# Row score tiles in pairs of neighbouring PSUM banks, one VectorE maximum for both

## The chip, the cores and the metric

The kernel runs on the 8 cores of one Trainium2 chip, each with its own sequence of the batch; no core talks to another. The metric is the device time in microseconds of the slowest core. The program is the same on all cores and so is its order.

## The reference, cut to what matters

One transformer block with adaptive layer norm, for x of 8 x 512 x 128: a norm modulated by six vectors made from c, attention with 16 heads of 8 dimensions (rotated queries and keys, GELU on both), a second norm, and a mixture of 16 experts, of which 8 are chosen by token, with one shared expert.

```
h = layernorm(x) * (1 + ca) + sa
q, k = gelu(rope(h @ wqr + bqr)), gelu(rope(h @ wkr + bkr))      # 16 heads of 8
scores = q k^T * 8**-0.5, causal; attn = softmax(scores)
x = x + ga * ((attn @ v) @ wo + bo)
h = layernorm(x) * (1 + cb) + sb
x = x + gb * (sum over chosen experts of w_down(silu(w_gate h) * (w_up h)) + shared expert)
```

The softmax needs the maximum of every row of scores (per query and head, over the keys). This is the part that the change touches.

## The kernel before, in words

A core holds 512 queries in 4 blocks of 128. The attention is done in two halves of 256 queries (h = 0, 1) and in 4 quads of heads (g = 0 to 3), each quad with 4 heads, called lanes. For each half and quad, in this order:

- "row" steps: TensorE multiplies one block of 128 queries with the keys of one or more heads into one PSUM bank (L843) and adds the causal mask with a second matmul (L845). VectorE takes the maximum along the keys of each head (L638) into mx. Half 0 has 3 row tiles in a quad: tile 0 is query block 0, 4 heads x 128 keys; tiles 1 and 2 are query block 1, 2 heads x 256 keys each. Half 1 has 8: tiles 0 to 3 are query block 3, one head x 512 keys each; tiles 4 to 7 are query block 2, one head x 384 keys. That makes 12 + 32 = 44 tiles.
- "split": VectorE copies the maxima into mcol in a rounded format (L651) and the remainder by a subtraction (L653).
- "turn": TensorE brings the maxima beside the queries (L853, L855), ScalarE copies the result to qm_stack (L422).
- "col" steps: TensorE computes the scores transposed, keys by queries, with the maximum already subtracted (L868); ScalarE takes the exponential into probs (L444); GpSimd clears what lies above the diagonal (L323).
- "attend" steps: TensorE sums the values with these weights (L882).

After the attention of a half come its epilogue (L897 back to the query layout, norm, output projection L912, second norm, L918, routing L925) and 17 experts (gate and up matmuls L950 to L952, tanh, two VectorE products L722 and L731, down matmul L967, ScalarE weighting L483, GpSimd sum L336). Experts of half 0 run between the attention steps of half 1. Ahead of all this, GpSimd and ScalarE split the expert weights into a high and a low part (L435, L310) and GpSimd multiplies w_down by the gate (L316).

PSUM has 8 banks. The row tiles go around in banks 0 to 3: tile n (counted over the whole run) uses bank n % 4 as long as n < 24, and n % 2 after that, because banks 2 and 3 then serve the epilogue and the experts. Before TensorE writes tile n it waits for the maximum of the last tile in the same bank (semaphore dve_rows). Banks 4 and 5 take turns as "units" for turn and col steps.

The order of the steps on each engine is not written out: work_orders() simulates the engines with a cost in nanoseconds for every step, keeps for each step the longest way to the end (with a bonus by kind, FAVOUR), and lets each engine take, among the steps that could start within 50 ns of the earliest, the one with the longest way. Where the plan leaves TensorE idle for more than 300 ns ahead of the first attend step of half 1, it puts in filler matmuls (step "warm", L782) that keep TensorE at work. Each engine then runs its list strictly in order, and waits on semaphores. The planner's costs are thus not only bookkeeping: they decide the order of all five lists. The change alters the cost of the row steps: 600 or 470 for a maximum before.

Of the kernel before, what the change touches and what calls it, by code (L numbers as in the profile page):

```python
# [44 lines left out]
VW = DH + 1  # L45


ROW_BANKS = 4
WIDE_ROWS = 24


HALVES = 2
# [23 lines left out]
def adaln_block(nc, x, mod_in, proj_in, trig, wv, late_in, mask, wg, wu, wd, out):  # L76
    with ExitStack() as ctx:
# [89 lines left out]
        def b_rot(k):  # L167
            return banks[:, 1 + k, :]

        def row_bank(n):  # L170
            return n % ROW_BANKS if n < WIDE_ROWS else n % 2

        def row_tile(n):
            return banks[:, row_bank(n), :]

        def unit_tile(u):
            return banks[:, 4 + u % 2, :]

# [42 lines left out]
        pv_no = {step[1:]: n for n, step in enumerate(step for step in orders["pe"] if step[0] == "attend")}  # L221
        mask_no = {step[1:]: n for n, step in enumerate(step for step in orders["pool"] if step[0] == "mask")}

        last_wide = max(n for n in range(len(row_no)) if row_bank(n) >= 2)

        def quad(h, g):

# [288 lines left out]
        def _(dve):  # L516
# [110 lines left out]
                    v.tensor_copy(dst[:, :, r, :, VW * r:VW * r + DH], src[:, :, r, :, :]).then_inc(dve_v, 1)  # L627

            def row_max(h, g, t):
                n = row_no[h, g, t]  # L630
                dve.wait_ge(pe_rows, n + 1)
                if h == 0:
                    tile_, dst = row_tile(n), mx[:, 0, :] if t == 0 else mx[:, 1, 2 * t - 2:2 * t]
                elif t < LANES:
                    tile_, dst = row_tile(n), mx[:, 3, t:t + 1]
                else:
                    tile_, dst = row_tile(n)[:, 0:384], mx[:, 2, t - LANES:t - LANES + 1]
                v.tensor_reduce(dst, tile_.rearrange("p (a c) -> p a c", a=dst.shape[1]), AX.X, ALU.max).then_inc(dve_rows, 1)  # L638

            def split_max(h, g):  # L640

                q = quad(h, g)
                ns = slice(HN * h, HN * (h + 1))
                dve.wait_ge(dve_rows, row_no[h, g, ROW_TILES[h] - 1] + 1)
                if q == 0:
                    dve.wait_ge(pool_zero, 3)
                else:

                    dve.wait_ge(pe_units, unit_no[("turn", *divmod(q - 1, QUADS))] + 1)
                dst = mcol[:, ns, :].rearrange("p n (c r) -> p n c r", c=LANES)  # L650
                v.tensor_copy(dst[:, :, :, MROW], mx[:, ns, :]).then_inc(dve_mcol, 1)  # L651
                dve.wait_ge(dve_mcol, 2 * q + 1)
                v.tensor_tensor(dst[:, :, :, MROW + 1], mx[:, ns, :], dst[:, :, :, MROW].bitcast(F32), ALU.subtract).then_inc(dve_mcol, 1)  # L653
                dve.wait_ge(dve_mcol, 2 * q + 2)
# [121 lines left out]
        def _(pe):  # L776
# [48 lines left out]

            def row_tiles(h, g, t):

                n = row_no[h, g, t]
                before = [m for m in range(n) if row_bank(m) == row_bank(n)]
                if before:  # L830

                    pe.wait_ge(dve_rows, before[-1] + 1)
                if t == 0 and h == 0:
                    pe.wait_ge(act_units, unit_no["queries", g] + 1)
                    pe.wait_ge(dve_keys, len(DVE_LANES) * (g + 1))
                    pe.wait_ge(act_keys, len(ACT_LANES) * (g + 1))
                if t == 0 and h == 1:
                    pe.wait_ge(keys_laid, 16 * LANES)

                m, heads = ((0, range(LANES)) if t == 0 else (1, range(2 * t - 2, 2 * t))) if h == 0 else (3, [t]) if t < LANES else (2, [t - LANES])  # L840
                cols = (m + 1) * P
                dst = row_tile(n)[:, 0:len(heads) * cols].rearrange("p (a c) -> p a c", c=cols)
                mm(dst, q_stack[:, g, m * P:cols], k_stack[:, g, heads[0]:heads[-1] + 1, 0:cols], start=True, stop=False, skip_group_check=True)  # L843

                mm(dst[:, :, m * P:cols], identb[:, :], mask_sb[:, :].rearrange("p (a c) -> p a c", a=1).broadcast_to([P, len(heads), P]),  # L845
                   start=False, stop=True, skip_group_check=True).then_inc(pe_rows, 1)
# [135 lines left out]
            for step in orders["pe"]:  # L982
                if step[0] in ("queries", "keys"):
                    stack(*step)
                    if step == ("keys", 0):
                        keep_warm(2, row_tile(0))
# [72 lines left out]
    return range(HN * h, HN * (h + 1))  # L1059


def on_diagonal(h, k):

    return h == 0 or k >= LANES
# [2 lines left out]
def work_orders():  # L1067
# [31 lines left out]
    gated = [add("pool", 1760, ("gated_weights", j)) for j in range(len(PIECES))]  # L1099


    dve_row, turned, pe_turn, done_cols, attended, masked = [], [], [], [], {}, {}
    for h in range(HALVES):
        for g in range(QUADS):
            for t in range(ROW_TILES[h]):
                n = len(dve_row)
                back = ROW_BANKS if n < WIDE_ROWS else 2
                ns = (460, 355, 355)[t] if h == 0 else 300 if t < LANES else 250
                pe = add("pe", ns, ("row", h, g, t), *([flat] if h else laid[g]), dve_row[-back] if n >= back else None)
                dve_row.append(add("dve", 470 if h and t >= LANES else 600, ("row", h, g, t), pe, ("dve", ("split", h, g - 1)) if g else None))  # L1110
            dve = add("dve", 300, ("split", h, g), dve_row[-1], *pe_turn[-1:])

            read_before = done_cols[-2] if len(done_cols) >= 2 else None
# [15 lines left out]
    ready, routed, normed, read = {}, {}, {}, {}  # L1129
    for h in range(HALVES):  # L1130
        at = add("act", 480, ("xs", h), attended[h, QUADS - 1], flat)
        at = add("pe", 440, ("back", h), at, *dve_row[WIDE_ROWS - 2:WIDE_ROWS])
# [143 lines left out]
```

## Time and profile before

| | us |
|---|---|
| median of 3 runs | 126.69 |
| lowest, highest run | 126.25, 136.94 |
| span of the profiled execution, slowest core | 125.1 |
| spans of the 8 cores | 123.2 to 125.1 |
| TensorE busy | 113.9 (91%) |
| VectorE busy | 91.8 (73%), 242 instructions |
| ScalarE busy | 81.1 (65%) |
| GpSimd busy | 69.5 (56%) |

The profiled execution is known by its span only; its own time lies between the first and the last instruction, and the runs have 1.15 us (lowest) to 1.6 us (median) beside it. The share of busy time is an average over stages with different limits: a start bound by loads and by the norm (to 24 us), the first half's attention (to some 42 us), then the second half's attention beside the first half's epilogue and experts, then the experts of the second half. Engines: PE is TensorE (matmuls), PEld its weight loads, DVE VectorE, ACT ScalarE, POOL GpSimd. The granted clock of TensorE is given as a share of its full speed.

### The profile page before, as it was taken

How to read it: one execution, taken by the hardware profiler on the slowest of the kernel's cores; microseconds unless marked ns; L12 is line 12 of the kernel's file. 1: busy time of each engine (PE TensorE's matmuls, PEld its weight loads, DVE VectorE, ACT ScalarE, POOL GpSimd, SP SyncE). 2: the span in 40 equal slices, each digit the busy share in tenths (PEclk: the TensorE clock that was granted, in tenths of full speed). 3: DMA queues.
4: the chain of work that ended last, by engine and by line, in shares of the span. 5: the costliest groups of instructions: out<-in, count | busy, mean ns of one | idle time of the engine just before them, and what ended most of it. 6: DMA issues, size and time to landing. Idle time of an engine off the chain costs nothing.

```text
span 125.1 us, 2563 instructions; the slowest of 8 cores (123.2 to 125.1 us)
## 1 busy us (share of the span) xinstructions
PE 113.9 (91%) x856; PEld 84.6 (68%) x856; DVE 91.8 (73%) x242; ACT 81.1 (65%) x199; POOL 69.5 (56%) x109
## 2 busy tenths in 40 slices
PE   5969985899859999999999999999999999999970
PEld 2256323463646666677656688899998989999960
DVE  5778985499999866757897785437876897777751
ACT  4052039999957145677664878748659977888860
POOL 8619379997897624305050230804677785556660
PEclk9986999999997799999999999999999999999998
DMA  2999992000340000000000000000000001000001
GB/s 84 161 299 308 317 337 123 0 5 3 74 96 0 0 3 5 0 0 0 0 5 0 0 5 0 3 0 5 0 0 0 3 5 42 0 0 0 5 0 42
DMA packets 2872, 6.03 MB, mean 48 GB/s; under 512 B 395, under 2 KB 2092, under 8 KB 2476
## 3 DMA queue, kind: packets, MB, share of 16 engines
q1 hardware_dynamic: 2860, 5.88, 16.2%
q8 instruction: 7, 0.11, 0.4%
q14 instruction: 5, 0.04, 0.1%
HBM read 5.09 MB, written 0.26 MB: 43 GB/s over the span
## 4 chain that ended last, share of the span: by engine, by line
PE 59%; DVE 13%; POOL 8%; issue 7%; DMA 5%; ACT 4%; SPq 1%; POOLq 1%; DVEq 0%
PE banks L868 10%; PE banks L967 9%; PE banks L882 9%; PE banks L843 8%; DMA proj_sb<-in_proj 5%; PE banks L950 5%; PE banks L952 5%; PE banks L951 5%; DVE mx L638 3%; POOL k_stack L286 3%; DVE k_stack L618 3%; PE banks L845 2%; DVE mcol L651 1%; PE banks L853 1%; ACT q_stack L392 1%
## 5 line engine op out<-in xcount | busy, mean ns | idle before, releaser
L336 POOL TENSOR_TENSOR xt<-xt,qk 128x256 f32<-128x256 f32 x33 | 24.2, 733 | 15.0 <-ACT qk L483 13.1
L638 DVE TENSOR_REDUCE mx<-banks 128x1 f32<-128x512 f32 (+3 forms) x44 | 26.6, 638 | 6.9 <-PE banks L845 6.6
L444 ACT ACTIVATE probs<-banks 128x384 f32<-128x384 f32 (+1 forms) x48 | 23.9, 526 | 11.3 <-PE banks L868 10.7
L323 POOL TENSOR_SCALAR_AFFINE_SELECT probs<-probs 128x256 f32<-128x256 f32 x32 | 12.8, 408 | 29.1 <-ACT probs L444 29.0
L967 PE MATMUL banks<-wd_raw,hid 128*128 128x128 f32 x136 | 20.7, 278 | 0.6 <-DVE hid L731 0.5
L483 ACT ACTIVATE qk<-banks,comb 128x128 f32<-128x128 f32 x62 | 19.3, 368 | 3.0 <-PE banks L967 1.3
L722 DVE SCALAR_TENSOR_TENSOR qk<-qk,banks 128x256 f32<-128x256 f32 x34 | 14.2, 417 | 8.0 <-ACT qk L468 8.0
L868 PE MATMUL banks<-qm_stack,k_stack 128*128 128x256 f32 x96 | 19.2, 301 | 0.2
L843 PE MATMUL banks<-k_stack,q_stack 128*128 128x512 f32 (+1 forms) x44 | 19.3, 468 | 0.0
L967 PEld LDWEIGHTS banks<-wd_raw,hid 128*128 128x128 f32 x136 | 17.8, 190 | 1.2 <-DVE hid L731 0.9
L731 DVE TENSOR_TENSOR hid<-qk,banks 128x256 f32<-128x256 f32 x34 | 14.2, 419 | 3.7 <-PE banks L967 1.3
L468 ACT ACTIVATE qk<-banks 128x256 f32<-128x256 f32 x34 | 13.1, 386 | 4.7 <-PE banks L952 2.6
L868 PEld LDWEIGHTS banks<-qm_stack,k_stack 128*128 128x128 f32 x96 | 14.3, 195 | 2.8 <-issue 1.2
L882 PE MATMUL banks<-probs,vpad 128*32 128x256 f32 (+1 forms) x192 | 12.6, 353 | 0.0
L782 PE MATMUL banks<-probs 128*128 128x512 bf16 x34 | 11.1, 465 | 1.3 <-DVE probs L518 1.3
L950 PE MATMUL banks<-qk_hi,wg_hi 128*128 128x256 f32 x34 | 12.1, 356 | 0.0
L845 PE MATMUL banks<-mask_sb,identb 128*128 128x128 bf16 (+2 forms) x44 | 11.5, 262 | 0.0
L843 PEld LDWEIGHTS banks<-k_stack,q_stack 128*128 128x128 f32 x44 | 8.9, 203 | 3.1 <-DVE mx L638 1.6
L952 PE MATMUL banks<-qk_hi,wu_hi 128*128 128x256 f32 x34 | 9.6, 281 | 0.0
L950 PE MATMUL banks<-qk_hi,wu_hi 128*128 128x256 f32 x34 | 9.5, 280 | 0.0
L951 PE MATMUL banks<-qk_hi,wu_lo 128*128 128x256 f32 x34 | 9.5, 280 | 0.0
L952 PE MATMUL banks<-qk_hi,wg_hi 128*128 128x256 f32 x34 | 9.5, 280 | 0.0
(126 smaller groups left out, 211.0 us busy)
## 6 DMA issues: line engine op xcount, KB each, us to landing
wg_raw<-in_wg SPq DMA_DIRECT2D x1, 1088.0 KB, 11.0
wu_raw<-in_wu SPq DMA_DIRECT2D x1, 1088.0 KB, 13.1
wd_raw<-in_wd SPq DMA_DIRECT2D x1, 1088.0 KB, 15.3
trig_sb<-in_trig SPq DMA_DIRECT2D x1, 512.0 KB, 8.4
k_stack<-trig_sb SPq DMA_DIRECT2D x4, 128.0 KB, 2.5
mod_sb<-in_mod SPq DMA_DIRECT2D x1, 384.5 KB, 5.3
proj_sb<-in_proj SPq DMA_DIRECT2D x1, 339.0 KB, 6.8
xt<-in_x SPq DMA_DIRECT2D x1, 256.0 KB, 3.1
```

The costliest lines, as they stand in the source:

```text
L336: pool.tensor_tensor(y, y, ye[:, n % 2, :], ALU.add).then_inc(pool_sum, 1)
L444: act.activation(dst, unit_tile(u)[:, 0:dst.shape[1]], ACT.Exp, scale=SCALE).then_inc(act_units, 1)
L483: ins = act.activation(ye[:, n % 2, cols], b_y(n)[:, cols], ACT.Copy, scale=comb[:, HN * h + t, e - 1:e])
L638: v.tensor_reduce(dst, tile_.rearrange("p (a c) -> p a c", a=dst.shape[1]), AX.X, ALU.max).then_inc(dve_rows, 1)
L722: v.scalar_tensor_tensor(out=th[:, n % 2, :], in0=th[:, n % 2, :], scalar=1.0, in1=b_gu(n)[:, 0:HT], op0=ALU.add, op1=ALU.mult).then_inc(d ...
L843: mm(dst, q_stack[:, g, m * P:cols], k_stack[:, g, heads[0]:heads[-1] + 1, 0:cols], start=True, stop=False, skip_group_check=True)
L868: last = mm(unit_tile(u)[:, HT * j:HT * (j + 1) - q0], k_stack[:, g, k % LANES, block * P:(block + 1) * P], qm_stack[:, quad(h, g) % 2, q0 ...
L882: last = mm(b_attn(h)[LANE * c:LANE * (c + 1), HT * gp + q0:HT * (gp + 1)], vpad[:, j, LANES * g + c, :], probs[h][:, g % 2, c, P_AT[h][j] ...
L950: mm(dst, hi[:, e, :], h2_hi[:, cols], start=(m == 0), stop=False, skip_group_check=True)
L951: mm(dst, lo[:, e, :], h2_hi[:, cols], start=False, stop=False, skip_group_check=True)
L952: last = mm(dst, hi[:, e, :], h2_lo[:, cols], start=False, stop=True, skip_group_check=True)
L967: last = mm(b_y(n)[:, P * t:P * (t + 1)], hid[:, n % 2, P * t:P * (t + 1)], wd_gb[:, n % NF, :], start=True, stop=True)
```

## The change

Row tiles are put into groups. A group of two tiles takes two neighbouring banks (0-1 or 2-3, in turn), and VectorE takes the maxima of both tiles in one instruction. In half 0 tile 0 of each quad stays alone (always in bank 0) and tiles 1 and 2 form a pair (always in banks 2-3). In half 1 the tiles are paired (0, 1), (2, 3), (4, 5), (6, 7), but only as long as the tile number is below 24; from then on each tile is a group of its own in bank 0 or 1 as before. That makes 10 pairs and 24 single tiles, 34 maxima in all. dve_rows counts groups now: TensorE waits, ahead of a tile, for the last group that used the tile's bank, and the maximum of a group waits for the last tile of the group. In the planner a single maximum costs 690 (560 for 384 keys) and a pair 1215 (955).

```
-        def row_bank(n):
-            return n % ROW_BANKS if n < WIDE_ROWS else n % 2
+        groups = row_groups()
+        group_no = {(h, g, t): i for i, (h, g, tiles, _) in enumerate(groups) for t in tiles}
+        def row_bank(h, g, t):
+            _, _, tiles, first = groups[group_no[h, g, t]]
+            return first + t - tiles[0]
...
             def row_max(h, g, t):
-                n = row_no[h, g, t]
-                dve.wait_ge(pe_rows, n + 1)
+                _, _, tiles, first = groups[group_no[h, g, t]]
+                dve.wait_ge(pe_rows, row_no[h, g, tiles[-1]] + 1)
...
+                tile_ = banks[:, first:first + len(tiles), 0:per * width].rearrange("p b (a c) -> p b a c", a=per)
+                v.tensor_reduce(dst.rearrange("p (b a) -> p b a", a=per), tile_, AX.X, ALU.max).then_inc(dve_rows, 1)
...
             def row_tiles(h, g, t):
-                n = row_no[h, g, t]
-                before = [m for m in range(n) if row_bank(m) == row_bank(n)]
+                before = groups_before(groups, group_no[h, g, t], row_bank(h, g, t))
                 if before:
                     pe.wait_ge(dve_rows, before[-1] + 1)
...
+def row_groups():
+    groups, n = [], 0
+    for h in range(HALVES):
+        for g in range(QUADS):
+            for tiles in (((0,), (1, 2)) if h == 0 else ((0, 1), (2, 3), (4, 5), (6, 7))):
+                if n < WIDE_ROWS:
+                    groups.append((h, g, tiles, 2 * (len(groups) % 2)))
+                else:
+                    groups.extend((h, g, (t,), (n + i) % 2) for i, t in enumerate(tiles))
+                n += len(tiles)
+    return groups
+def groups_before(groups, i, bank):
+    return [m for m in range(i) if groups[m][3] <= bank < groups[m][3] + len(groups[m][2])]
...
(work_orders)
-            for t in range(ROW_TILES[h]):
-                n = len(dve_row)
-                back = ROW_BANKS if n < WIDE_ROWS else 2
-                ns = (460, 355, 355)[t] if h == 0 else 300 if t < LANES else 250
-                pe = add("pe", ns, ("row", h, g, t), *([flat] if h else laid[g]), dve_row[-back] if n >= back else None)
-                dve_row.append(add("dve", 470 if h and t >= LANES else 600, ("row", h, g, t), pe, ("dve", ("split", h, g - 1)) if g else None))
+            for h2, g2, tiles, first in groups:
+                if (h2, g2) != (h, g):
+                    continue
+                for t in tiles:
+                    before = groups_before(groups, len(dve_row), first + t - tiles[0])
+                    ns = (460, 355, 355)[t] if h == 0 else 300 if t < LANES else 250
+                    pe = add("pe", ns, ("row", h, g, t), *([flat] if h else laid[g]), dve_row[before[-1]] if before else None)
+                ns = (560 if h and tiles[0] >= LANES else 690) + (len(tiles) - 1) * (395 if h and tiles[0] >= LANES else 525)
+                dve_row.append(add("dve", ns, ("row", h, g, tiles[0]), pe, ("dve", ("split", h, g - 1)) if g else None))
```

## Rows read from the trace of the kernel before

**Rows 1.** Spans of the cores: us, mean granted TensorE clock.
```profile
core 0: 124.9 us, clock 0.979
...
core 2: 123.2 us, clock 0.980
core 3: 125.1 us, clock 0.970
...
core 6: 124.8 us, clock 0.970
```

**Rows 2.** Busy us (instructions) by stretch, core 3; last: clock, DMA share, GB/s.
```profile
30.80:37.00 6.20, 4.49 (x26) 2.93 (x24) 5.98 (x11) 5.32 (x12) 5.59 (x7) 1.00 0.37 85
...
42.00:55.00 13.00, 13.00 (x123) 8.14 (x122) 8.17 (x18) 6.87 (x15) 3.76 (x9) 0.98 0.01 2
55.00:71.50 16.50, 16.50 (x157) 10.99 (x155) 13.75 (x41) 11.09 (x24) 3.49 (x9) 1.00 0.00 1
71.50:92.00 20.50, 20.50 (x202) 18.47 (x202) 13.20 (x46) 14.81 (x42) 8.79 (x22) 1.00 0.01 2
92.00:123.00 31.00, 28.81 (x239) 27.67 (x237) 22.76 (x65) 24.12 (x75) 20.52 (x31) 1.00 0.02 6
```

**Rows 3.** VectorE in order of time, core 3: start us, us, instruction.
```profile
30.82 1.89 DVE L638 TENSOR_REDUCE mx<-banks 128x4 f32<-128x512 f32 x3
32.74 0.64 DVE L651 CAST mcol<-mx 128x8 fp32r<-128x8 f32 x1
...
35.55 1.00 DVE L651 CAST mcol<-mx 128x8 fp32r<-128x8 f32 x1
36.59 0.32 DVE L653 TENSOR_TENSOR mcol<-mx,mcol 128x8 fp32r<-128x8 f32 x1
...
39.49 0.17 DVE L651 CAST mcol<-mx 128x8 fp32r<-128x8 f32 x1
...
42.64 1.02 DVE L638 TENSOR_REDUCE mx<-banks 128x1 f32<-128x384 f32 x2 [0.48 <-PE banks L845]
```

**Rows 4.** GpSimd in order of time, core 3.
```profile
31.79 1.56 POOL L316 TENSOR_TENSOR wd_raw<-wd_raw,gates 128x640 f32<-128x640 f32 x1
...
34.70 1.82 POOL L310 TENSOR_TENSOR wu_lo<-wu_raw,wu_hi 128x768 fp32r<-128x768 f32 x1
```

**Rows 5.** TensorE in order of time, core 3; in brackets the idle time before.
```profile
35.34 0.42 PE L868 MATMUL banks<-qm_stack,k_stack 128*128 128x256 f32 x2
37.05 0.36 PE L853 MATMUL banks<-q_stack,identr 128*128 128x256 f32 x1 [1.29 <-DVE mcol L653]
```

**Rows 6.** VectorE's groups by line and shape: busy us, mean ns, idle before.
```profile
L638 DVE TENSOR_REDUCE mx<-banks 128x1 f32<-128x512 f32 x16 | 10.4, 686 | 2.6 <-PE banks L845 2.4
L638 DVE TENSOR_REDUCE mx<-banks 128x1 f32<-128x384 f32 x16 | 8.7, 556 | 4.3 <-PE banks L845 4.2
...
L519 DVE MEMSET k_stack<- 128x2048 f32 x1 | 1.8, 1765 | 0.4 <-issue 0.4
```

**Rows 7.** VectorE in order of time, two rows of core 2, then one of core 6.
```profile
36.69 2.64 DVE L638 TENSOR_REDUCE mx<-banks 128x4 f32<-128x512 f32 x4
...
39.90 3.75 DVE L638 TENSOR_REDUCE mx<-banks 128x1 f32<-128x512 f32 x7
...
36.67 2.64 DVE L638 TENSOR_REDUCE mx<-banks 128x4 f32<-128x512 f32 x4
```

**Rows 8.** Busy us by engine, 37 to 42 us: first core 2, then core 6.
```profile
37.00:42.00 5.00, 4.94 (x36) 3.39 (x36) 4.87 (x10) 2.73 (x6) 4.58 (x6) 1.00 0.01 2
...
37.00:42.00 5.00, 4.94 (x25) 3.55 (x25) 4.73 (x9) 2.55 (x6) 4.25 (x6) 0.68 0.00 2
```

**Rows 9.** TensorE's weight loads in order of time, core 3, after a wait.
```profile
43.41 0.19 PEld L843 LDWEIGHTS banks<-k_stack,q_stack 128*128 128x128 f32 x1 [0.41 <-DVE mx L638]
...
65.71 0.19 PEld L843 LDWEIGHTS banks<-k_stack,q_stack 128*128 128x128 f32 x1 [0.41 <-DVE mx L638]
```

**Rows 10.** The page's costliest groups, the filler matmuls.
```profile
L782 PE MATMUL banks<-probs 128*128 128x512 bf16 x34 | 11.1, 465 | 1.3 <-DVE probs L518 1.3
```

More of the change, by code:

```diff
@@ L45 @@
 VW = DH + 1
-ROW_BANKS = 4
 WIDE_ROWS = 24
@@ L168, in b_rot @@
             return banks[:, 1 + k, :]
-        def row_bank(n):
-            return n % ROW_BANKS if n < WIDE_ROWS else n % 2
-        def row_tile(n):
-            return banks[:, row_bank(n), :]
         def unit_tile(u):
@@ L222, in adaln_block, with row_tile @@
         mask_no = {step[1:]: n for n, step in enumerate(step for step in orders["pool"] if step[0] == "mask")}
-        last_wide = max(n for n in range(len(row_no)) if row_bank(n) >= 2)
+        groups = row_groups()
[3 more added lines that the diff above has]
+            return first + t - tiles[0]
+        def row_tile(h, g, t):
+            return banks[:, row_bank(h, g, t), :]
+        last_wide = max(i for i, (_, _, _, first) in enumerate(groups) if first >= 2)
         def quad(h, g):
@@ L629, in row_max @@
             def row_max(h, g, t):
-                n = row_no[h, g, t]
-                dve.wait_ge(pe_rows, n + 1)
+                _, _, tiles, first = groups[group_no[h, g, t]]
+                dve.wait_ge(pe_rows, row_no[h, g, tiles[-1]] + 1)
                 if h == 0:
-                    tile_, dst = row_tile(n), mx[:, 0, :] if t == 0 else mx[:, 1, 2 * t - 2:2 * t]
+                    per, width, dst = (4, 128, mx[:, 0, :]) if t == 0 else (2, 256, mx[:, 1, 2 * t - 2:2 * tiles[-1]])
                 elif t < LANES:
-                    tile_, dst = row_tile(n), mx[:, 3, t:t + 1]
+                    per, width, dst = 1, 512, mx[:, 3, t:tiles[-1] + 1]
                 else:
-                    tile_, dst = row_tile(n)[:, 0:384], mx[:, 2, t - LANES:t - LANES + 1]
-                v.tensor_reduce(dst, tile_.rearrange("p (a c) -> p a c", a=dst.shape[1]), AX.X, ALU.max).then_inc(dve_rows, 1)
+                    per, width, dst = 1, 384, mx[:, 2, t - LANES:tiles[-1] - LANES + 1]
+                tile_ = banks[:, first:first + len(tiles), 0:per * width].rearrange("p b (a c) -> p b a c", a=per)
+                v.tensor_reduce(dst.rearrange("p (b a) -> p b a", a=per), tile_, AX.X, ALU.max).then_inc(dve_rows, 1)
             def split_max(h, g):
@@ L643, in split_max @@
                 ns = slice(HN * h, HN * (h + 1))
-                dve.wait_ge(dve_rows, row_no[h, g, ROW_TILES[h] - 1] + 1)
+                dve.wait_ge(dve_rows, group_no[h, g, ROW_TILES[h] - 1] + 1)
                 if q == 0:
@@ L841, in row_tiles @@
                 cols = (m + 1) * P
-                dst = row_tile(n)[:, 0:len(heads) * cols].rearrange("p (a c) -> p a c", c=cols)
+                dst = row_tile(h, g, t)[:, 0:len(heads) * cols].rearrange("p (a c) -> p a c", c=cols)
                 mm(dst, q_stack[:, g, m * P:cols], k_stack[:, g, heads[0]:heads[-1] + 1, 0:cols], start=True, stop=False, skip_group_check=True)
@@ L985, in _ @@
                     if step == ("keys", 0):
-                        keep_warm(2, row_tile(0))
+                        keep_warm(2, banks[:, 0, :])
                         pe.wait_ge(dve_const, 2)
@@ L1099, in work_orders @@
     gated = [add("pool", 1760, ("gated_weights", j)) for j in range(len(PIECES))]
+    groups = row_groups()
     dve_row, turned, pe_turn, done_cols, attended, masked = [], [], [], [], {}, {}
@@ L1131, in work_orders @@
         at = add("act", 480, ("xs", h), attended[h, QUADS - 1], flat)
-        at = add("pe", 440, ("back", h), at, *dve_row[WIDE_ROWS - 2:WIDE_ROWS])
+        at = add("pe", 440, ("back", h), at, dve_row[max(i for i, group in enumerate(groups) if group[3] >= 2)])
         at = add("dve", 800, ("norm", h), at)
```

## The prediction

> **What bounds the kernel now.** I read the spans of the cores first [rows 1]: the slowest core, whose trace the page shows, took 125.1 us, the quickest 123.2 us, with the same program. The median run is 126.69 us, so some 1.6 us lie around this span (1.15 us by the lowest run, 126.25 us); the sum below is made on 125.1 us and 1.5 us are added.
>
> Then the busy time by stretch [rows 2]. From 42 us to 92 us TensorE is busy without a break, and from 92 us it is busy 28.81 of 31.00 us. There VectorE has slack: 8.17 of 13.00 us, 13.75 of 16.50 us. Only ahead of that is it the other way round: from 30.8 to 37.0 us VectorE is busy 5.98 of 6.20 us and TensorE 4.49. So a VectorE instruction saved counts only if it lies before about 42 us, and only if TensorE then starts its dense part earlier.
>
> The order in time of VectorE in that stretch [rows 3] is a chain without a pause: three maxima of a quad (1.89 us), the cast of the maxima into mcol, the subtraction, the next quad. The cast takes 0.17 us at 39.49, but 0.64 us at 32.74 and 1.00 us at 35.55. Beside it stands GpSimd's order in time [rows 4]: one instruction runs from 31.79 for 1.56 us, so to 33.35, and the slow cast ends at 33.38; the next runs from 34.70 for 1.82 us, to 36.52, and the cast of 35.55 ends at 36.55. Both slow casts end within 0.03 us of the end of a GpSimd instruction: they wait for it, whenever they began. TensorE's largest hole is the result [rows 5]: it sits idle 1.29 us until the subtraction of 36.59 is done.
>
> **The change: what one instruction saves.** A maximum over 512 columns lasts 686 ns, one over 384 columns 556 ns [rows 6]: 130 ns for 128 columns, 1.02 ns a column. In a row without a pause they follow each other sooner than they last: three take 1.89 us [rows 3], (1.89 - 0.69)/2 = 0.60 us each, of which 512 x 1.02 = 0.52 us are columns. Two of 384 take 1.02 us, so the second adds 0.46 us, of which 0.39 are columns. The fixed part that a pair saves is thus 0.07 to 0.08 us; I take 0.07. No row shows a maximum over two banks. Bounds: if the second bank streamed at the rate of the memset of 2048 columns (1765 ns, 0.86 ns a column [rows 6]) a pair would take 0.69 + 0.44 = 1.13 us against 1.29 now, 0.16 us less; if crossing to the second bank cost as much as a whole second instruction, 2 x 0.69 = 1.37 us, 0.08 us more. The nearest rows are the maxima themselves, hence 1.22 us.
>
> The Trainium skill (VectorE: DVE Perf Modes, the section on the TRN2 errata) gives a read of PSUM 120 cycles of fixed cost at 0.96 GHz, 125 ns an instruction. By that the three maxima in a row would need 3 x 658 ns = 1.97 us and they took 1.89, so the trace disagrees; by the page a pair would save 0.125 us, an estimate, and the same four pairs that count below would be worth 0.5 us in place of 0.28.
>
> **How many of them count.** Forty-four maxima become thirty-four: tiles (1, 2) of each of the four half-0 quads, all four pairs of the first half-1 quad, the first two pairs of the second. That is 10 x 0.07 = 0.7 us of VectorE's time in all.
> - Half 0, quads 0 to 2: three pairs, 0.21 us. They lie ahead of the two casts that end with a GpSimd instruction. VectorE arrives earlier at the cast and waits longer; the subtraction comes at the same time. Worth 0. What hides them are the GpSimd instructions of [rows 4]; if the new order puts these elsewhere, the cover is gone, and there is 0.21 us to win and up to 0.47 + 0.83 = 1.3 us besides (0.64 and 1.00 against 0.17).
> - Half 0, quad 3, and the first three pairs of half 1: on core 2, whose clock did not drop, VectorE runs seven maxima in one piece, 3.75 us [rows 7], so there it leads: 4 x 0.07 = 0.28 us. TensorE has other work in its queue then (4.94 of 5.00 us busy [rows 8]), so I count half, 0.1 us.
> - The rest lie where TensorE is full: 0.
>
> **What it adds: banks are held in pairs.** Today tile n waits for the reading of tile n-4, a bank at a time. Afterwards a pair's first tile waits until both tiles of the pair two groups back are read, 0.52 us later than now; in half 0 tiles (1, 2) always take banks 2-3 and tile 0 always bank 0, so tile 1 of a quad can't be written until the pair of the quad before is read. TensorE takes its queue in order, so behind such a wait stand the turn, the score columns, the weighted sums. In half 0: after the pair of quad g, VectorE has a split (0.35 us, or 0.82 us and 1.3 us with the slow casts [rows 3]) and the single maximum (0.60 us); meanwhile TensorE writes two tiles, for which the trace gives 0.9 us to the end of the second and some 0.2 us for the signal. 0.95 against 1.1 us: up to 0.15 us late after a fast split, nothing after a slow one. Quads 2 and 3 follow slow ones, so 0 to 0.15 us for quad 1. In half 1, six pairs wait on a pair. The trace has four waits of TensorE's weight load for a maximum, 0.41 us each, of which one at 43.41 lies at these tiles and one at 65.71 in the part whose banks don't change [rows 9]. Bounds: 0 where other work covers it, 6 x 0.52 = 3.1 us where every wait grows by a whole tile. Nearest to the rows are two or three waits grown by a part: 0.2 us.
> Also, the maximum of a pair can't start before its second tile is written. Where VectorE trails, as it does in [rows 7], that costs nothing; where it waits for TensorE, the split comes 0.39 us later (the 384 columns of the tile that would have been read already), and a turn not yet due hides it.
>
> **What it moves: the order.** All engine orders come from a planner inside the kernel, and its costs change: a pair costs 1215 or 955, but a single now 690 or 560 in place of 600 or 470. The 20 single tiles of half 1 look 20 x 90 = 1.8 us dearer to it, in the part where TensorE is the bound. So turns, columns, experts and the order of GpSimd and ScalarE can swap places. It also decides how many filler matmuls stand in the queue. There are 34 of them over all, 465 ns mean [rows 10]; one more in the dense part would cost about that. No instruction of the real work is added or lost, so in the dense part a swap costs only if TensorE runs dry. I can bound this from both sides only by what holes exist: 1.29 us to win [rows 5], and as much to lose if a similar hole opens. I take 0.
>
> **Sum.** 125.1 - 0.1 (maxima) + 0.2 (banks) + 0 (order) = 125.2 us of span, 126.7 us with the rest; since the lowest of the runs shown is 126.25, I put it at 126.6 us. No change that can be measured.
>
> **Rivals.**
> 1. *The banks decide, slower.* TensorE stops in order at the first tile of a pair, in half 1, two to six times by 0.35 to 0.5 us each: +0.7 to +3.1 us. A hole there can also bring the clock down: core 6 began the maxima of quad 3 with core 2 (36.67 and 36.69 us [rows 7]) and ended 1.6 us later (124.8 against 123.2 [rows 1]), with a granted clock of 0.68 against 1.00 from 37 to 42 us [rows 8], behind the same hole. It decides once TensorE's added waits pass the 0.3 us that VectorE saves. For: VectorE is the later one in [rows 7]. Against: between two row tiles the queue has columns and sums. It gives 127.3 to 129.8 us. Chance 0.22, of which 0.08 beyond 2%.
> 2. *The hole closes, faster.* The GpSimd instructions fall elsewhere or the pairs spread TensorE's work into the hole: tiles 1 and 2 of quad 3, now written before it, would be written inside it. Then 1.29 us of idleness and the drop of the clock behind it (1.6 us on cores 3 and 6) go. But core 0, without that drop, took 124.9 us [rows 1]; the slowest core then gains 0.2 us by the clock and up to 1.3 by the hole: 125.1 to 126.3 us. To pass 2% (124.2) the order must improve later as well. Chance 0.17, of which 0.05 beyond 2%.
> 3. *The pair does not read faster.* If a maximum over two banks costs 1.37 us, the 0.3 us turn into a loss of 4 x 0.08 = 0.3: 127.0 us, within my main range. Chance 0.05.
> 4. *The order decides, slower.* The dearer singles make the planner place the half-1 splits late, and the second half's norm runs TensorE dry: the idle part after 92 us is 2.2 us now [rows 2]; double it and it is 128.8 us. Chance 0.06, of which 0.02 beyond 2%.
> The main case has 0.50, with a range of its own of 126.0 to 127.2 us.
>
> **Numbers.** 126.6 us. The range 125.3 to 128.4 us leaves out the far ends of rivals 1, 2 and 4, under 2 in 10 together. A change of 2%, 2.5 us, is about what a measurement of this kernel can tell from none: faster 0.05, same 0.85, slower 0.10.
>
> **What would show it.** Ten maxima of 1024 or 768 columns at about 1.21 and 0.95 us in the list of forms, and no hold between two; a cast near 33 or 36 us that still ends with a GpSimd instruction; a hole of 1 us or more in TensorE ahead of the turn of quad 2; TensorE full from 42 to 92 us; waits of the row weight loads for a maximum that total under 2 us. It is wrong if these waits pass 3 us, if the hole is gone and every core holds its full clock, or if TensorE shows gaps after 42 us.

## The result, and the profile after

The change is slower: a median of 129.72 us against 127.09 us, ratio 1.0231 with a 95% interval of 1.0164 to 1.0299. The interval lies wholly above 1, and it runs across 1.02: that the change costs time is shown, that it costs more than 2% is not. I had forecast 126.6 us, at most 128.4. Some executions of these kernels take 136 us and more, with cores of a die at a lower granted clock (one is in the median of 127.09 us), and all ratios and mean spans here leave them out.

The profiled execution took 130.56 us, with spans of 125.3 to 128.8 us over the cores. The groups of VectorE's maxima, core 4 (busy us, mean ns | idle before), show that the pair itself costs what was forecast:

```profile
L642 DVE TENSOR_REDUCE mx<-banks 128x1 f32<-128x384 f32 x12 | 6.4, 554 | 3.0 <-PE banks L848 2.9
L642 DVE TENSOR_REDUCE mx<-banks 128x1 f32<-128x512 f32 x8 | 5.3, 689 | 2.6 <-PE banks L848 2.6
L642 DVE TENSOR_REDUCE mx<-banks 128x4 f32<-128x1024 f32 x4 | 4.9, 1217 | 0.0
L642 DVE TENSOR_REDUCE mx<-banks 128x2 f32<-128x1024 f32 x4 | 4.8, 1220 | 0.1
...
L642 DVE TENSOR_REDUCE mx<-banks 128x2 f32<-128x768 f32 x2 | 1.9, 953 | 0.6 <-PE banks L848 0.6
```

1.22 and 0.95 us for a pair, against 686 and 556 ns for one tile [rows 6].

The busy time by stretch of core 4 answers to [rows 2] (columns as there):

```profile
30.80:37.00 6.20, 5.11 (x30) 3.46 (x29) 6.00 (x9) 5.84 (x14) 5.58 (x6) 1.00 0.37 85
42.00:55.00 13.00, 13.00 (x120) 8.47 (x119) 9.37 (x17) 7.62 (x16) 3.90 (x10) 1.00 0.01 2
...
68.00:80.00 12.00, 11.48 (x94) 7.24 (x87) 4.93 (x25) 6.84 (x16) 3.19 (x8) 0.79 0.00 1
80.00:92.00 12.00, 11.07 (x95) 9.96 (x95) 8.45 (x25) 6.65 (x19) 3.96 (x12) 0.92 0.01 2
```

TensorE is busier than before from 30.8 to 37 us (5.11 against 4.49 us). The damage is late: from 68 to 92 us, where TensorE had been full, it is idle 0.5 + 0.9 us, and the granted clock of this core is 0.79 in the first of the two stretches. The weight loads in order of time, core 4, with the idle time before in brackets, name the wait:

```profile
72.30 0.30 PEld L871 LDWEIGHTS banks<-qm_stack,k_stack 128*128 128x128 f32 x2 [0.21 <-ACT probs L447]
...
74.18 0.30 PEld L871 LDWEIGHTS banks<-qm_stack,k_stack 128*128 128x128 f32 x2 [0.42 <-ACT probs L447]
...
76.06 0.50 PEld L871 LDWEIGHTS banks<-qm_stack,k_stack 128*128 128x128 f32 x2 [0.81 <-ACT probs L447]
77.69 0.50 PEld L871 LDWEIGHTS banks<-qm_stack,k_stack 128*128 128x128 f32 x2 [0.81 <-ACT probs L447]
```

The score columns (L871) wait for ScalarE's exponentials to free a unit bank, and between them the queue holds only the routing of half 0 and short weighted sums (at 75.05 us, for instance). What ought to stand there are the experts of half 0. The first transposes of the second norm (first and last start in us, all halves) and the first expert matmuls, on core 2, before and after:

```profile
L918 PE MATMUL banks<-proj_sb,xn x4: 273/300/329, 67.5 to 92.5; 128*128 128x128 f32 x4
...
L950 PE MATMUL banks<-qk_hi,wg_hi x34: 280/367/388, 71.5 to 116.7; 128*128 128x256 f32 x34
```
```profile
L921 PE MATMUL banks<-proj_sb,xn x4: 272/272/273, 71.2 to 90.8; 128*128 128x128 f32 x4
...
L953 PE MATMUL banks<-qk_hi,wg_hi x34: 277/366/390, 76.4 to 118.7; 128*128 128x256 f32 x34
```

Half 0's second norm comes 3.7 us later and its experts 4.9 us later, while the attention of half 1 ends sooner. The planner has moved the epilogue of half 0 behind attention steps, and these then have nothing to alternate with.

The new order also gains something early, so that the loss is larger than it looks. TensorE on core 2 from the first maximum to the first attend step, then from there to the start of the last VectorE instruction, before and after (length, busy us, clock, DMA share, GB/s):

```profile
26.16:41.09 14.93, 13.08 (x72) 1.00 0.17 37
41.09:120.70 79.61, 77.98 (x709) 1.00 0.01 3
```
```profile
26.52:39.49 12.97, 11.87 (x67) 1.00 0.19 43
39.49:122.77 83.28, 80.03 (x718) 1.00 0.01 3
```

2.0 us are won ahead of the first attend step and 3.7 us lost behind it. Some of this is work that has only moved across that border. Over both together TensorE idles 0.9 us more (4.35 us for 3.48) and is counted busy 0.8 us longer; what makes up the busy part is not shown.

The clock comes on top. The same hole, by core: busy TensorE us and granted clock, core 4 first, then core 2.

```profile
72.00:76.00 4.00, 3.63 (x29) 0.88 0.00 0
76.00:80.00 4.00, 4.00 (x25) 0.50 0.00 0
80.00:84.00 4.00, 4.00 (x36) 0.76 0.00 0
```
```profile
72.00:76.00 4.00, 3.63 (x30) 1.00 0.01 4
76.00:80.00 4.00, 4.00 (x45) 1.00 0.00 0
80.00:84.00 4.00, 4.00 (x38) 1.00 0.00 0
```

Equally busy at first, one falls to the lower of the two levels (1.2 GHz) and does 25 matmuls in the time in which the other does 45. In the mean over the runs the median core's span is 123.8 us before and 125.8 us after; the slowest core's is 124.7 to 125.0 and 128.0 us. So of 3.1 us, 2.0 fall on every core and some 1.1 on the slowest alone. In the trace the three cores with the longest spans are those that lose the clock in the hole.

To compare kernels I use one more number, read from the trace of each core: the time from the first maximum to the start of the last VectorE instruction. It leaves out the start, which shifts single cores by up to 2 us. On cores whose clock holds in it, it is 94.4 to 94.8 us before and 96.1 to 96.4 us after. Below, this is "the stretch", and differences are those of the means over such cores.

### The profile page after: what moved, and what is told of

Its sections match the earlier page's. It is cut to its first block, busy times and chain, and to the rows that moved or that the text cites. A ratio compares the mean times of both kernels' runs of the same rounds, so it can differ in the third digit from the quotient of the medians.

```text
span 128.8 us, 2558 instructions; the slowest of 8 cores (125.3 to 128.8 us)
## 1 busy us (share of the span) xinstructions
PE 117.1 (91%) x858; PEld 85.8 (67%) x858; DVE 91.4 (71%) x232; ACT 81.9 (64%) x199; POOL 69.9 (54%) x109
## 4 chain that ended last, share of the span: by engine, by line
PE 63%; ACT 11%; POOL 6%; DVE 6%; DMA 5%; issue 5%; SPq 1%; POOLq 1%; DVEq 0%; ACTq 0%
PE banks L871 10%; PE banks L885 9%; PE banks L970 9%; PE banks L846 8%; PE banks L953 6%; PE banks L955 5%; PE banks L954 5%; DMA proj_sb<-in_proj 5%; ACT k_stack L406 3%; POOL k_stack L289 3%; PE banks L848 3%; ACT probs L447 2%; DVE hid L735 2%; PE banks L813 2%; PE banks L856 1%
## 5 line engine op out<-in xcount | busy, mean ns | idle before, releaser
L642 DVE TENSOR_REDUCE mx<-banks 128x1 f32<-128x384 f32 (+5 forms) x34 | 25.6, 782 | 6.3 <-PE banks L848 6.0
L871 PE MATMUL banks<-qm_stack,k_stack 128*128 128x256 f32 x96 | 19.7, 307 | 0.4 <-ACT probs L447 0.3
L871 PEld LDWEIGHTS banks<-qm_stack,k_stack 128*128 128x128 f32 x96 | 14.4, 196 | 6.5 <-ACT probs L447 4.3
L846 PE MATMUL banks<-k_stack,q_stack 128*128 128x512 f32 (+1 forms) x44 | 17.9, 437 | 0.0
L885 PE MATMUL banks<-probs,vpad 128*32 128x256 f32 (+1 forms) x192 | 14.1, 385 | 0.2 <-POOL probs L326 0.2
L953 PE MATMUL banks<-qk_hi,wg_hi 128*128 128x256 f32 x34 | 12.6, 370 | 1.1 <-DVE hid L735 1.1
L786 PE MATMUL banks<-probs 128*128 128x512 bf16 x36 | 12.0, 471 | 1.3 <-DVE probs L521 1.3
L955 PE MATMUL banks<-qk_hi,wu_hi 128*128 128x256 f32 x34 | 9.8, 288 | 0.0
L953 PE MATMUL banks<-qk_hi,wu_hi 128*128 128x256 f32 x34 | 9.8, 288 | 0.0
L846 PEld LDWEIGHTS banks<-k_stack,q_stack 128*128 128x128 f32 x44 | 8.4, 191 | 2.0 <-issue 1.6
L955 PE MATMUL banks<-qk_hi,wg_hi 128*128 128x256 f32 x34 | 9.8, 288 | 0.0
## 6 DMA issues: line engine op xcount, KB each, us to landing
k_stack<-trig_sb SPq DMA_DIRECT2D x4, 128.0 KB, 2.4
```

The lines of the kernel that those rows point to most:

```text
L642: v.tensor_reduce(dst.rearrange("p (b a) -> p b a", a=per), tile_, AX.X, ALU.max).then_inc(dve_rows, 1)
L871: last = mm(unit_tile(u)[:, HT * j:HT * (j + 1) - q0], k_stack[:, g, k % LANES, block * P:(block + 1) * P], qm_stack[:, quad(h, g) % 2, q0 ...
L885: last = mm(b_attn(h)[LANE * c:LANE * (c + 1), HT * gp + q0:HT * (gp + 1)], vpad[:, j, LANES * g + c, :], probs[h][:, g % 2, c, P_AT[h][j] ...
L953: mm(dst, hi[:, e, :], h2_hi[:, cols], start=(m == 0), stop=False, skip_group_check=True)
L955: last = mm(dst, hi[:, e, :], h2_lo[:, cols], start=False, stop=True, skip_group_check=True)
```

## The experiments

### Order and pair taken apart

Theory A: the new order costs the time. Rival B: the pairs do (banks held in twos, the wait for the second tile). Two kernels cross the one with the other. The edits, in work_orders(), are that the rows are planned as in one kernel and the list of VectorE is rewritten for the other (cut to the rewriting for pairs in the old order):

```
+    last = {(h, g, tiles[-1]): (h, g, tiles[0]) for h, g, tiles, _ in groups}
+    orders["dve"] = [step if step[0] != "row" else ("row", *last[step[1:]]) for step in orders["dve"] if step[0] != "row" or step[1:] in last]
```

> The pairs and their banks as in the change, but the order of every engine is that of the kernel before (a pair's maximum stands where the maximum of its second tile stood). Theory A (the new order costs the time): as fast as before within 0.5%, 126.3 to 127.0 us, with TensorE full from 42 to 92 us. Rival B (the pairs cost it: banks held in twos, VectorE waiting for the second tile): 1.5 to 2.5% slower, 128.5 to 129.8 us, with waits of the row weight loads for a maximum above 3 us.

> The mirror of it: every tile has its own maximum and banks go around one at a time as before, but the order of every engine is that of the change (the two maxima of a pair stand next to each other where the pair stood). Theory A: 2 to 2.6% slower, 129 to 130 us, with TensorE waiting for the exponentials from 68 to 76 us. Rival B: as fast as before within 0.5%.

Measured: pairs in the old order 1.0083 (1.0053 to 1.0113), single maxima in the new order 1.0134 (1.0079 to 1.0190). Both theories hold a part, and neither all.

| first maximum to end, us | old order | new order |
|---|---|---|
| single maxima | 94.4 to 94.8 | 96.1 to 96.4 |
| pairs | 96.3 to 96.4 | 96.1 to 96.4 |

In the new order the pair is worth nothing by this measure, for or against: 1.6 us of loss are the order alone, with TensorE short by the same 0.5 and 0.9 us from 68 to 92 us. The ratios of the two kernels in the new order, 1.0134 and 1.0231, still differ. That lies in the slowest core (126.6 and 128.0 us in the mean of four runs each), not in the median one (125.5 and 125.8). Single maxima too lose the clock in the hole, on two cores of the trace for three; whether the pairs or chance make the slowest core worse is not shown. In the old order the pairs cost 1.8 us, which I had put at 0.1. TensorE in order of time, pairs in the old order, core 1, idle time in brackets:

```profile
28.94 0.51 PE L847 MATMUL banks<-k_stack,q_stack 128*128 128x512 f32 x1 [0.39 <-DVE mx L643]
32.28 0.49 PE L847 MATMUL banks<-k_stack,q_stack 128*128 128x512 f32 x1 [1.43 <-DVE mx L643]
38.85 0.36 PE L857 MATMUL banks<-q_stack,identr 128*128 128x256 f32 x1 [0.91 <-DVE mcol L658]
```

The matmul at 32.28 is tile 0 of quad 2. It was written ahead of need before; now it waits for the maximum of tile 0 of quad 1, as both use bank 0, while bank 1 stands empty through half 0. The turn of quad 0 is queued behind it. The delay is passed on to VectorE and GpSimd of the same core:

```profile
34.27 0.17 DVE L656 CAST mcol<-mx 128x8 fp32r<-128x8 f32 x1 [0.91 <-PE banks L859]
36.56 1.79 DVE L656 CAST mcol<-mx 128x8 fp32r<-128x8 f32 x1
...
36.49 1.82 POOL L314 TENSOR_TENSOR wu_lo<-wu_raw,wu_hi 128x768 fp32r<-128x768 f32 x1
```

GpSimd's instruction comes later, because the clearing ahead of it waits for the exponentials, and the cast of quad 2 starts 0.07 us behind its start. It is held for 1.79 us, 1.02 us on this core before.

### Bank 1 put to use

Theory C says that this stop is the whole cost of the pairs in the old order.

```
-                    groups.append((h, g, tiles, 2 * (len(groups) % 2)))
+                    groups.append((h, g, tiles, g % 2 if len(tiles) == 1 else 2 * (len(groups) % 2)))
```

> Pairs in the order of the kernel before, as in the first experiment, but tile 0 of a half-0 quad takes bank 0 and bank 1 in turn, so that it waits for the maximum of two quads back and no longer for that of the quad before. Theory C (what the pairs cost in the old order is TensorE's stop ahead of tile 0 of quad 2, 1.4 us with the turn of quad 0 behind it): the stretch from the first maximum to the last instruction falls from 96.4 us to about 94.6 us on the cores whose clock holds, the ratio to before from 1.008 to 0.995 to 1.000. Rival D (the pairs' own banks, or the later maximum of the second tile, cost it): still 96 us and above, 1.005 to 1.01.

Measured: 1.0050 (1.0020 to 1.0079), 95.5 to 95.9 us. C holds for a part: the stop of 1.43 us is gone, and with it 0.7 of the 1.8 us. What is left is in part D's: TensorE idles up to 0.90 us (core 2; 0.61 on core 1) ahead of the next tile, which waits for the pair of quad 1 in banks 2-3. One VectorE instruction of the split of quad 2 is still held for 1.45 to 1.76 us on every core. How the rest divides between the two is not shown.

### The planner's costs

Is it the dearer singles that make the order bad, or the dependence on pairs?

```
-                ns = (560 if h and tiles[0] >= LANES else 690) + (len(tiles) - 1) * (395 if h and tiles[0] >= LANES else 525)
+                ns = len(tiles) * (470 if h and tiles[0] >= LANES else 600)
```
(and, in the kernel before, 690 and 560 for 600 and 470)

> The change, but the planner is told 600 (470) for a single maximum and 1200 (940) for a pair. Theory A, in the form that the costs of the singles make the order bad: 0 to 1% slower, 126.5 to 128 us. If instead the dependence on pairs makes the order bad, or rival B holds: 2% slower, as the change.

> The kernel before with nothing changed but the planner's cost of a single maximum, 690 and 560 for 600 and 470. Theory A in the form of costs: 2 to 3% slower, 129 to 130.5 us. Rival B: as before within 0.5%, since no pair is there.

Measured: single maxima at the new costs 1.0195 (1.0149 to 1.0241), 97.4 to 97.9 us. No pair is in that kernel, so the two numbers alone do this much, though by an order that is not the change's. For the pairs at the old costs a single run counts, 125.3 us; that is below the named range, and it was repeated:

> Pairs planned at the old costs, a second time, for its interval: 0.985 to 0.993 to before, 94.1 us from the first maximum to the last instructions.

0.9932 (0.9906 to 0.9959), 93.9 to 94.2 us: faster than before, and at the edge of what was named. The work is that of the change; only the planner's numbers differ (690 for 600, 560 for 470), and they decide between 0.7% gained and 2.3% lost.

### The late epilogue

If the late half-0 epilogue is how the order costs the time, a bonus for it alone should give the time back.

```
+    ("epilogue", 0): 4000,
```

> The change, with one planner bonus added: 4000 for the epilogue of half 0, so that it goes ahead in the order. Theory A (the experts of half 0 become ready too late, so TensorE runs dry between 68 and 90 us): faster than the change, the first expert matmul at least 2 us earlier and the ratio to before 1.00 to 1.012. Without that cause: 1.02 to 1.03 as the change.

Measured: 0.9971 (0.9943 to 0.9998), more than Theory A had named. The stretch is 94.6 to 95.1 us, and the slowest core's mean span is 124.6 us for 128.0: the lost clock has gone with the hole. The first expert matmul starts 5.0 us earlier; core 2, to be put beside the rows above:

```profile
L953 PE MATMUL banks<-qk_hi,wg_hi x34: 278/366/387, 71.4 to 117.8; 128*128 128x256 f32 x34
```

TensorE's first 50 steps are the same in both lists, and both have 36 filler matmuls (34 before), so neither the early part nor the number of fillers is what the bonus changed. The early gain stays (13.2 us from the first maximum to the first attend step on core 2, for 14.9 before).

### The held casts

The forecast rested on casts that end with a GpSimd instruction [rows 3, 4]. Theory E: only the copy form is held.

```
-                v.tensor_copy(dst[:, :, :, MROW], mx[:, ns, :])
+                v.tensor_tensor(dst[:, :, :, MROW], mx[:, ns, :], mx[:, ns, :], ALU.max)
```

> The kernel before, with one edit: the first instruction of the split is a tensor_tensor maximum of mx with itself (the same values) and no longer a copy. Theory E (the copy is held until GpSimd's running instruction ends; two tensor operands are not): the two slow ones, 0.64 and 1.00 us, become 0.2 to 0.45 us, the subtraction ahead of TensorE's 1.29 us hole comes up to 1.1 us earlier, and the time falls by 0.3 to 1%. Rival F (VectorE is only slowed by sharing, whatever the form): the instruction still takes 0.6 to 1.0 us there and the time is the same within 0.3%.

> The pairs planned at the old costs, 600 and 470 a tile, with the split by tensor_tensor as well. Theory E: VectorE's chain to 41 us loses another 0.5 to 1.2 us of held copies; the ratio to before 0.975 to 0.99. Rival F: as the pairs at old costs alone, 0.985 to 0.99.

Measured: 0.9984 (0.9945 to 1.0022) and 0.9905 (0.9868 to 0.9941); the second kernel's stretch is the 93.9 to 94.2 us of the pairs at old costs. E falls. F named the outcome, but not the reason: the instruction is not slowed by sharing, it is held to the end of another. VectorE and GpSimd of the first kernel, core 2:

```profile
33.18 0.66 DVE L651 TENSOR_TENSOR mcol<-mx 128x8 fp32r<-128x8 f32 x1
...
36.00 1.03 DVE L651 TENSOR_TENSOR mcol<-mx 128x8 fp32r<-128x8 f32 x1
```
```profile
32.25 1.56 POOL L316 TENSOR_TENSOR wd_raw<-wd_raw,gates 128x640 f32<-128x640 f32 x1
...
35.18 1.83 POOL L310 TENSOR_TENSOR wu_lo<-wu_raw,wu_hi 128x768 fp32r<-128x768 f32 x1
```

Still both end with GpSimd's instruction (33.84 and 33.81; 37.03 and 37.01). Of these two forms neither escapes. So the length of GpSimd's instruction should:

```
-                pool.tensor_tensor(lo[:, es, :], raw[:, es, :], hi[:, es, :].bitcast(F32), ALU.subtract).then_inc(pool_wlo, 1)
+                for a in range(es.start, es.stop, 2):
+                    part = slice(a, min(a + 2, es.stop))
+                    ins = pool.tensor_tensor(lo[:, part, :], raw[:, part, :], hi[:, part, :].bitcast(F32), ALU.subtract)
+                ins.then_inc(pool_wlo, 1)
```
(and the same for the gated weights)

> The kernel before, but each of GpSimd's large weight instructions (six experts, 1.55 to 1.83 us) is written as three of two experts. Theory G (a VectorE instruction on SBUF waits until the GpSimd tensor_tensor that is running has ended, whatever its own form): the two held casts of quads 1 and 2 shrink from 0.64 and 1.00 us to below 0.65 us each, at best 0.2; TensorE's hole of 1.29 us shrinks by as much and the ratio is 0.992 to 0.998. Rival: the casts are late for another reason (the maxima's own completion), they stay at 0.6 and 1.0 us, ratio 1.000 to 1.003 by GpSimd's added overhead.

> Pairs planned at the old costs, with GpSimd's large weight instructions in three pieces each. Theory G: the held copy of 0.98 us of quad 1 falls below 0.65 us; 0 to 0.5 us faster than pairs at the old costs, ratio to before 0.985 to 0.992, the fastest kernel. Rival: 0.99 to 0.995.

VectorE of the first, core 2:

```profile
35.78 0.24 DVE L657 CAST mcol<-mx 128x8 fp32r<-128x8 f32 x1
36.06 0.65 DVE L659 TENSOR_TENSOR mcol<-mx,mcol 128x8 fp32r<-128x8 f32 x1
```

Theory G holds on this core: the cast of 1.01 us takes 0.24, TensorE's hole is 0.84 us for 1.29. But the next instruction is now held by the next piece, three pieces take 2.10 us where one took 1.83, and nothing is gained in the mean: 94.3 to 95.1 us (without core 1) for 94.4 to 94.8. A ratio can't be given (126.84 us is the one run that counts); with pairs at the old costs it is 0.9931 (0.9878 to 0.9985), no gain over those.

Nor is a hold always over when a piece ends. VectorE and GpSimd of the same kernel, core 1:

```profile
29.88 4.84 DVE L657 CAST mcol<-mx 128x8 fp32r<-128x8 f32 x1
...
28.78 2.09 POOL L321 TENSOR_TENSOR wd_raw<-wd_raw,gates 128x256 f32<-128x256 f32 x3
30.84 2.08 POOL L312 TENSOR_TENSOR wg_lo<-wg_raw,wg_hi 128x256 fp32r<-128x256 f32 x3
32.88 1.81 POOL L321 TENSOR_TENSOR wd_raw<-wd_raw,gates 128x256 f32<-128x256 f32 x3
```

The cast ends at 34.72 us, 0.03 us behind the last of an unbroken row of pieces, and the core's span is 128.7 us. Ten of the 18 executions of the two kernels in pieces took 129.7 to 131.6 us, each with one or two such long cores. Whether it is this hold each time, and why it skips the ends between pieces, is not shown.

### What the pairs cost in a good order

The order made for pairs at the old costs is the best so far. Is it the order or the pair?

> One maximum per tile and banks one at a time, executed in the order that the planner makes for pairs at the old costs. It separates the order from the pair in the fastest kernel so far. If the pair itself brings nothing (all of it is the order): 94.0 to 94.3 us from the first maximum to the end as with pairs, ratio 0.985 to 0.995. If the pair's shorter VectorE time brings it: 94.5 us or more, 0.995 to 1.00.

> Pairs planned at the old costs, tile 0 of the half-0 quads in banks 0 and 1 in turn. In an order made for the stop at bank 0 the other bank should bring little: equal to pairs at the old costs within 0.3%, ratio to before 0.987 to 0.994, 94.0 us from the first maximum to the end. If bank 0 was still a stop in that order: 93.5 us and below, 0.983 to 0.988.

Measured: single maxima in that order 0.9883 (0.9849 to 0.9918), 93.3 to 93.6 us. By the stretch it is neither named outcome: the pair doesn't bring nothing, it costs 0.6 us. Bank 1 for tile 0 gives 0.9942 (0.9916 to 0.9968), 94.1 to 94.8 us, no gain. There the planner saw the other banks as well and made another list for TensorE, so this kernel does not test the bank alone. TensorE's hole before the turn of quad 2 is filled by the order alone; core 2, single maxima:

```profile
30.80:37.00 6.20, 6.15 (x35) 4.38 (x36) 5.99 (x12) 5.53 (x13) 5.59 (x9) 1.00 0.38 85
```

Which pairs cost it? Two kernels in the same order have pairs in one half only.

```
+        if len(tiles) == 2 and h != 0:      # (h != 1 in the other)
+            groups.extend((h, g, (t,), None) for t in tiles)
+        ...
+        if h != 0 and n < WIDE_ROWS:
+            first = n % 4
```

> The same order, pairs in half 0 (four), single maxima and single banks in half 1. If the half-0 pairs cost the early part (VectorE waits 0.39 us for the second tile of quad 2, banks 2-3 are held): first maximum to first attend step 13.2 to 13.5 us as with all pairs, against 12.8 with singles. If not: 12.8 us.

> The same order, single maxima in half 0 and six pairs in half 1. If the half-0 pairs cost the early part: first maximum to first attend step 12.8 us and the time within 0.3% of the single maxima in this order (0.988). If the half-1 pairs cost it: 13.2 us or more and 0.99 to 0.995.

Measured: half 0 only 0.9901 (0.9867 to 0.9935), half 1 only 0.9872 (0.9833 to 0.9912). Means over the cores, in us:

| | first maximum to first attend step | the stretch |
|---|---|---|
| singles | 12.9 | 93.5 |
| pairs in half 1 only | 13.0 | 93.6 |
| pairs in half 0 only | 13.2 | 93.7 |
| all pairs | 13.2 | 94.1 |

So the half-0 pairs cost 0.3 us and the half-1 pairs 0.1; the ratios alone would not separate them, and 0.1 us is less than the cores of one kernel differ by. VectorE with pairs in half 0, core 0:

```profile
33.54 0.69 DVE L642 TENSOR_REDUCE mx<-banks 128x4 f32<-128x512 f32 x1
34.62 1.23 DVE L642 TENSOR_REDUCE mx<-banks 128x4 f32<-128x1024 f32 x1 [0.39 <-PE banks L848]
```

VectorE stands 0.39 us until the second tile of the pair of quad 2 is written; single maxima run through there (three in 1.89 us). The cast behind it is then held for a shorter time (0.23 us for 0.66), so that part of the 0.39 us comes back.

### A second hold, 60 us later

Of the 0.6 us, 0.3 lie elsewhere, and neither half's pairs alone bring them: from the second norm's transposes of half 0 to those of half 1 it is 25.0 us in this order with single maxima or with pairs in one half, and 25.3 to 25.4 us with all the pairs. TensorE, VectorE and GpSimd, pairs in the old order, core 1:

```profile
87.12 0.61 PE L916 MATMUL banks<-mod_sb,oT 128*128 128x128 f32 x4
...
88.20 0.42 DVE L679 TENSOR_TENSOR xt<-xn,banks 128x256 f32<-128x256 f32 x1
...
89.67 0.72 DVE L548 TENSOR_SCALAR rstd<-root 128x2 int32<-128x2 int32 x1
...
89.64 0.72 POOL L340 TENSOR_TENSOR xt<-xt,qk 128x256 f32<-128x256 f32 x1 [0.88 <-ACT qk L487]
```

The residual add starts 0.47 us after the matmuls' end (0.26 in this order with single maxima), and these 0.2 us bring the rstd instruction 0.03 us behind the start of a GpSimd sum, which holds it 0.72 us in place of 0.17. Is it the place of the instruction in VectorE's stream, which is ten maxima shorter?

```
+            for i in range(10):
+                dve.wait_ge(dve_warm, 1)
+                v.memset(spare[:, i:i + 1], 0.0)
```

> The same with ten one-column memsets, each behind a wait that has long been met, at the start of VectorE's stream, so that it holds as many instructions before the half-1 norm as with single maxima. Theory K (the 0.2 us later start of the residual add, and with it the held rstd instruction of 0.72 us, go with the place in VectorE's instruction stream): the residual add starts 0.27 us after TensorE's last projection matmul again, rstd takes 0.17 us, and the stretch between the two second-norm transposes of the halves is 25.0 us and no longer 25.3 to 25.4. Rival L (a matter of timing carried over from the attention): no change there, 25.3 to 25.4 us.

The same three engines of that kernel, core 0:

```profile
84.29 0.61 PE L919 MATMUL banks<-mod_sb,oT 128*128 128x128 f32 x4
...
85.16 0.41 DVE L682 TENSOR_TENSOR xt<-xn,banks 128x256 f32<-128x256 f32 x1
86.61 0.17 DVE L551 TENSOR_SCALAR rstd<-root 128x2 int32<-128x2 int32 x1
...
86.80 0.73 POOL L340 TENSOR_TENSOR xt<-xt,qk 128x256 f32<-128x256 f32 x1 [0.87 <-ACT qk L487]
```

0.26 us after the matmuls again, 0.17 us for rstd, and 25.0 to 25.1 us: theory K, against L. Ten idle instructions more make the stretch shorter, 93.7 to 93.9 us for 93.9 to 94.2. In the ratio, 0.9921 (0.9891 to 0.9951), that is too small to tell. What in the stream makes the 0.2 us was not shown.

## Why the prediction was wrong, by its own steps

- *What bounds the kernel.* Right up to 42 us. "No instruction of the real work is added or lost, so in the dense part a swap costs only if TensorE runs dry" points the right way, and TensorE did run dry: from 68 to 92 us by 1.4 us, where I had read a full engine as a safe one. Over the whole stretch the added idle time is half of the loss (0.9 of 1.7 us on core 2). Gaps after 42 us were the forecast's own sign of being wrong. That TensorE was full before is a property of the order, because experts of half 0 stood between the score columns.
- *"What it moves: the order", taken as 0.* The step that failed: the term was set to nothing because the holes that exist bounded it on both sides alike, which is no reason for 0. It measured 1.6 us on every core, by the late epilogue of half 0 (the bonus for it alone gives 1.4 of them back), and some 1.1 us more on the slowest core, where the clock fell. I had seen that 20 singles look 1.8 us dearer to the planner. With these costs and no pair the kernel loses 1.95%, in an order of its own.
- *Rival 4, the order, slower.* Nearest in kind, with the wrong half: the epilogue of half 0 came late, not the splits of half 1 or its norm; TensorE ran dry ahead of 92 us. It had a chance of 0.06, far too little for a term that the rows bounded only by the holes that exist.
- *"Banks are held in pairs", 0.2 us.* Mis-sized where the order isn't made for it: pairs cost 1.8 us in the old order, the longer hold of a cast included. I had looked at the pair's banks and at half 1, and left out that tile 0 stays in bank 0 alone, so that bank 1 is lost. In the change's own order the pairs measured 0.1 us, within what the cores differ by; the planner puts fillers and the turn of quad 0 ahead of that stop there. In the best order they cost 0.6 us. There VectorE's wait for the second tile, which "a turn not yet due hides", was hidden only in part.
- *What one pair saves.* Right: 1.22 and 0.95 us measured, 1.22 and 0.95 forecast. The first three maxima of a quad take 1.82 us with a pair and 1.89 without. That is 0.07 us. By the fixed term of the Trainium skill (VectorE: DVE Perf Modes, the section on the TRN2 errata), 120 cycles or 125 ns an instruction, it would have been 0.125 us, an estimate; the trace disagrees.
- *Three pairs ahead of the held casts, worth 0.* Right in kind: an instruction of either form ends with GpSimd's. That GpSimd's instruction holds others too (the subtraction 1.76 us, rstd 0.72 us) was not seen, and with it a delay of 0.2 us became one of 0.4 between the two second norms.
- *Rival 2, the hole closes.* It did close in the change: the 1.29 us ahead of the turn of quad 2 are not in its trace. It is part of the 2.0 us won ahead of the first attend step, and these were spent later. The two rivals on the order, 2 and 4, did not exclude each other: the 0 stood for a gain of 2.0 and a loss of 3.7 us.
- *Rival 1 and the clock.* The clock did fall behind a hole, but behind one of the order and not of the banks.
- *Rival 3.* Excluded by the 1217 ns.

## What to carry to other kernels

Where an order is made from costs, a changed cost is a change of the whole order: cross the old order with the new instruction and the new order with the old one before anything is said of the instruction. A merged instruction is to be paid for in what its inputs wait for and in how long its buffers are held; 0.07 us saved by each pair did not pay in any of the three orders tried (pairs cost 0.1, 0.6 and 1.8 us there). An engine that is full in the profile is full thanks to what stands in its queue.

## What the runs showed of the hardware

- A small VectorE instruction that reads SBUF (copy, tensor_scalar, tensor_tensor alike) and starts under a GpSimd tensor_tensor ends 0.02 to 0.04 us behind its end: 0.17 us became up to 1.80 us, in every kernel. Under GpSimd's affine_select it is the same (in the kernel before, the split's 0.32 and 0.42 us end 0.02 to 0.03 us behind one), only that this takes 0.4 us itself. Behind an unbroken row of GpSimd pieces one cast took 4.84 us. Maxima read from PSUM run through at 1.22 us beside the same GpSimd instructions. The Trainium skill (VectorE: DVE Perf Modes, the section on two Vector instructions with no wait between them) speaks of a second SBUF read interface, shared with GpSimd, that serves instructions with two SBUF inputs or in a 2-port mode. The trace agrees for the tensor_tensor form (1.03 us); whether the held casts run in such a mode no run here shows.
- An instruction's place in VectorE's stream can cost 0.2 us: 0.47 us from a matmul's end to the add that waits for it, 0.26 us with ten instructions more ahead.
- Of cores with the same hole of 0.37 us in 4, some keep the full clock (core 2: 1.00) and others fall to the lower level behind it (core 4: 0.50 from 76 to 80 us). In the change's trace that costs cores 3 and 5 some 1.3 us of the stretch (97.5 and 97.6 us for 96.2) and core 4, where it lasts longest, 3.1 us (99.3).
